# The opening of a gate attention stage placed inside the tail of the cross attention ahead of it

### What is the reference?

```python
x = _layernorm(x + _L0_xattn_ref(x, ctx_2048, ...), axis=-1)
x = _layernorm(x + _L0_ffn_ref(x, ...), axis=-1)

def _L0_ffn_ref(hidden_states, ln1_w, ln2_w, Wq, Wk, Wv, Wo, A, B, W_in_base, W_up_base, W_down):
    # 16 batches of 128 tokens, D = 512, H = 16, R = 16
    def _rmsnorm(x, w):
        v = jnp.mean(x * x, axis=-1, keepdims=True)
        return x * jax.lax.rsqrt(v + EPS) * w
    x = _rmsnorm(hidden_states, ln1_w)
    attn = _attention(x, Wq, Wk, Wv, Wo)          # causal, softmax, 16 heads of 32
    mod = MOD_SCALE * jnp.tanh(attn @ A)
    h = _rmsnorm(residual, ln2_w)
    gate_pre = h @ W_in_base.T + mod * (h @ A) @ B
    ...
```

### What does the change do?

The gate attention now wraps the cross attention: its SBUF and PSUM tiles are placed so that its first part can run while the cross attention ends (above the attention's own tiles, or on tiles of it that are free by then), and it passes an object whose parts are called at given points of the attention's programs. SyncE loads four tiles, the norm weights and two weight matrices at the start of the last round of eight units. VectorE computes the norms of the first four tiles by bn_stats (instead of a square with an accumulator on ScalarE) after unit 5 and splits the q weights; TensorE transposes four tiles within unit 6; VectorE scales and splits them after units 6 and 7 and splits the k weights, and the v weights ahead of the last residual. The high parts of these are taken by VectorE instead of ScalarE. TensorE runs projections 0 to 4 ahead of the last output projection and 5 to 7 behind it. The stage itself starts at tile 4. The input ring has 4 slots instead of 2. The last mixture stage has the same hooks, empty.

```diff
@@ cross attention, SyncE
+                            if lead and last and j > 0:
+                                lead.sync_unit(sp, j)
@@ cross attention, TensorE
                             for st in range(KT):
+                                if lead and last and j == 6 and st == 1:
+                                    pe.wait_ge(max_done, UNITS * 2 * KT)
+                                    lead.transposes(pe)
@@
                         project(B - 2, 0, UNITS * EXPS)
-                        project(B - 1, 1, UNITS * EXPS)
                     if lead:
                         pe.wait_ge(max_done, UNITS * 2 * KT)
                         lead.products(pe)
+                    if PROJ:
+                        project(B - 1, 1, UNITS * EXPS)
+                    if lead:
+                        lead.more_products(pe)
@@ cross attention, VectorE
+                            if lead and last:
+                                if j == 6:
+                                    dve.wait_ge(st_full, (UNITS - RING // 2) * EXPS)
+                                    dve.wait_ge(v_placed, B)
+                                lead.vector_unit(dve, j)
@@
                     for b in range(B - 2, B):
+                        if lead and b == B - 1:
+                            lead.logits(dve)
                         if PROJ:
                             add_residual(b, b, B // 2 - 1, b - B + 2)
-                        if lead and b == B - 1:
-                            lead.logits(dve)
@@ cross attention, GpSimd
+                            if lead and last and j == 6:
+                                lead.power(pool)
@@ gate attention, the new object
+        class Lead:
+            tiles = 4
+            def load(self, sp):
+                for n in range(4):
+                    load(sp, n)
+                sp.dma_start(minus_half[:, :], half_d).then_inc(const_ld, 16)
+                sp.dma_start(ln_w[:, :, :], ln_d).then_inc(const_ld, 16)
+                sp.dma_start(ident[:, :], ident_d).then_inc(ident_ld, 16)
+                load_weights(sp, 0, wq_d)
+                load_weights(sp, 1, wk_d)
+            def sync_unit(self, sp, j):
+                if j == 7:
+                    store_h(sp, 0)
+                    store_h(sp, 1)
+                    load_weights(sp, 2, wv_d)
+            def load_more(self, sp):
+                store_h(sp, 2)
+                store_h(sp, 3)
+                for n in range(4, 8):
+                    load(sp, n)
+            def transposes(self, pe):
+                pe.wait_ge(ident_ld, 16)
+                for n in range(4):
+                    pe.wait_ge(rms_done, n + 1)
+                    for dk in range(DK):
+                        mm = nc.tensor.transpose(turn_ps[:, n, dk * P:(dk + 1) * P], x[:, n, dk * P:(dk + 1) * P],
+                                                 ident[:, :])
+                    mm.then_inc(tr_full, 1)
+            def products(self, pe):
+                pe.wait_ge(h_done, 2)
+                for k in range(5):
+                    if k >= 2:
+                        pe.wait_ge(qk_done, k - 1)
+                    project(pe, k, k % 2)
+            def more_products(self, pe):
+                for k in range(5, BLOCKS):
+                    pe.wait_ge(qk_done, k - 1)
+                    project(pe, k, k % 2)
+            def first_weights(self, dve, which):
+                dve.wait_ge(w_ld[which], 16)
+                nc.vector.tensor_copy(w_hi[:, which, :, :], w_raw[:, which % 2, :, :]).then_inc(w_hi_done, 1)
+                weights_lo(dve, which)
+            def first_tile(self, dve, n):
+                take_x(dve, n, turn_ps[:, n, :])
+                dve.wait_ge(x1_done, n + 1)
+                nc.vector.tensor_copy(x1_hi[:, 0, :, tokens(n)], x1[:, n % 2, :, :]).then_inc(x1_hi_done, 1)
+                x1_low(dve, n)
+            def vector_unit(self, dve, j):
+                if j == 5:
+                    self.statistics(dve)
+                    dve.wait_ge(first_rstd_done, 1)
+                    for n in range(4):
+                        nc.vector.tensor_scalar(x[:, n, :], x[:, n, :], first_rstd[:, n:n + 1], None, ALU.mult
+                                                ).then_inc(rms_done, 1)
+                    self.first_weights(dve, 0)
+                if j == 6:
+                    dve.wait_ge(const_ld, 16 * NCONST)
+                    self.first_tile(dve, 0)
+                    self.first_tile(dve, 1)
+                if j == 7:
+                    self.first_tile(dve, 2)
+                    self.first_tile(dve, 3)
+                    self.first_weights(dve, 1)
+            def logits(self, dve):
+                self.first_weights(dve, 2)
+        attend(Lead())
@@ gate attention, TensorE
-                for n in range(4):
-                    transposes(n)
-                for c in range(AHEAD):
-                    project_first(c)
-                    project_second(c)
-                    if c == AHEAD - 1:
-                        project_v(0)
-                    transposes(c + 4)
-                pe.wait_ge(w_ld[2], 16)
+                project_v(0)
+                transposes(4)
+                transposes(5)
                 pe.wait_ge(w_ld[3], 32)
                 for f in range(DK):
                     for dk in range(DK):
...
                 mm.then_inc(wo_a_full, 1)
+                transposes(6)
                 scores(0)
+                transposes(7)
+                project_first(4)
+                project_second(4)
+                transposes(8)
                 pe.wait_ge(wo_a_done, 1)
                 transpose_max(0)
```

More of the change, by code:

```diff
@@ L757, in gate_attention, with lead_sb @@
         sem, sb = ph.sem, ph.sb
-        w_raw = sb(f"{tag}_w_raw", [P, 2, DK, D])
-        w_hi = sb(f"{tag}_w_hi", [P, 3, DK, D], F32R)
-        w_lo = sb(f"{tag}_w_lo", [P, 3, DK, D], F32R)
+        LEAD, STACKS, V_RAW = 130560, 65536, 81920
+        lead_end = LEAD
+        def lead_sb(name, shape, dt=F32):
+            nonlocal lead_end
+            tensor = ph.sb_at(f"{tag}_{name}", shape, dt, lead_end)
+            lead_end += -(-math.prod(shape[1:]) * 4 // 32) * 32
+            assert lead_end <= 212832
+            return tensor
@@ new lines, in gate_attention @@
+        w_raw = lead_sb("w_raw", [P, 2, DK, D])
+        w_hi = lead_sb("w_hi", [P, 3, DK, D], F32R)
+        w_lo = lead_sb("w_lo", [P, 3, DK, D], F32R)
+        x = lead_sb("x", [P, 4, D])
+        h_t = lead_sb("h_t", [P, 2, DK, P])
+        ident = lead_sb("ident", [P, P])
+        ln_w = lead_sb("ln_w", [P, 2, DK])
+        minus_half = lead_sb("minus_half", [P, 1])
+        first_stats = lead_sb("first_stats", [P, 4, 6])
+        first_mv = lead_sb("first_mv", [P, 4, 2])
+        first_mean = lead_sb("first_mean", [P, 4])
@@ new lines, in gate_attention @@
+        first_rstd = lead_sb("first_rstd", [P, 4])
+        minus_halves = lead_sb("minus_halves", [P, 4])
+        x1_hi = ph.sb_at(f"{tag}_x1_hi", [P, 2, DK, N], F32R, 0)
+        q_t = ph.sb_at(f"{tag}_q_t", [P, 2, DK, N], F32, STACKS // 4)
+        x1_lo = ph.sb_at(f"{tag}_x1_lo", [P, 2, DK, N], F32R, STACKS // 2)
+        k_t = ph.sb_at(f"{tag}_k_t", [P, 2, DK, N], F32, 3 * STACKS // 4)
+        x1 = ph.sb_at(f"{tag}_x1", [P, 2, DK, P], F32, V_RAW)
+        proj_ps, sc_ps, o_ps, misc_ps = ph.ps_shared([(f"{tag}_proj", [P, 2, D]), (f"{tag}_sc", [P, NJ, D]),
+                                                      (f"{tag}_o", [P, D]), (f"{tag}_misc", [P, D])])
@@ new lines, in gate_attention @@
+        (turn_ps,) = ph.ps_shared([(f"{tag}_turn", [P, 4, D])])
+        const_ld = sem(f"{tag}_const_ld")
+        first_step, first_mean_done, first_rstd_done, halves_set, ident_ld = [sem(f"{tag}_{n}") for n in (
+            "first_step first_mean_done first_rstd_done halves_set ident_ld").split()]
+        mask_ld = sem(f"{tag}_mask_ld")
+        w_ld = [sem(f"{tag}_w_ld{i}") for i in range(4)]
+        x_ld = [sem(f"{tag}_x_ld{i}") for i in range(4)]
+        h_stored = [sem(f"{tag}_h_stored{i}") for i in range(2)]
@@ new lines, in gate_attention @@
+        mod_stored = [sem(f"{tag}_mod_stored{i}") for i in range(2)]
+        names = ("ones_done w_hi_done w_lo_done wo_a_full wo_a_done sumsq_done mean_done rstd_done rms_done tr_full "
+                 "x1_done x1_hi_done x1_lo_done h_done qk_full qk_done v_full v_done s1_full max_done mT_full m_step m_ld "
+                 "st_full exp_done o_full sums_full recip_done o_normed mod_full mod_done").split()
+        (ones_done, w_hi_done, w_lo_done, wo_a_full, wo_a_done, sumsq_done, mean_done, rstd_done, rms_done, tr_full,
+         x1_done, x1_hi_done, x1_lo_done, h_done, qk_full, qk_done, v_full, v_done, s1_full, max_done, mT_full, m_step,
+         m_ld, st_full, exp_done, o_full, sums_full, recip_done, o_normed, mod_full, mod_done) = [
+             sem(f"{tag}_{n}") for n in names]
@@ new lines, in gate_attention, with bcast, tokens, wait_x1_free @@
```

(193 more changed lines are left out.)

126 lines of the change are left out of this document (28 added, 98 removed).

### What does the profiler show before the change?

How to read it: one execution, slowest core, us unless ns; L and a number is a source line. 1 busy time by engine, 2 the same in 40 slices (tenths; PEclk the granted TensorE clock), 3 DMA queues, 4 the chain that set the end, 5 groups by cost and what they waited for, 6 DMA issues and landing times. The chain is left out here.

```text
span 3359.4 us, 57603 instructions
## 1 busy us (share of the span) xinstructions
PE 2992.9 (89%) x21843; PEld 1749.4 (52%) x21844; DVE 2108.5 (63%) x2690; ACT 1530.4 (46%) x2642; POOL 926.5 (28%) x1393
## 2 busy tenths in 40 slices
PE   7999979999499959999996999799999997989997
PEld 4444323333266638888884676222222224767785
DVE  4666679997345543544444345899999992661167
ACT  3232328778323223333331333299999985321132
POOL 4444432333100001111110345423333331001154
PEclk9999969999689989999997999799999998899998
DMA  4232525553300033445343122423333333249975
GB/s 123 74 87 80 156 84 155 154 157 109 128 30 28 3 102 121 150 137 168 119 148 103 45 87 68 131 88 99 94 96 92 103 104 97 79 149 376 391 234 179
DMA packets 371013, 413.55 MB, mean 123 GB/s; under 512 B 62561, under 2 KB 247393, under 8 KB 369506
## 3 DMA queue, kind: packets, MB, share of 16 engines
q1 hardware_dynamic: 214672, 253.56, 24.3%
q10 hardware_dynamic: 133538, 99.12, 9.6%
q0 software_dynamic: 22528, 57.19, 5.5%
HBM read 299.82 MB, written 108.92 MB: 122 GB/s over the span
## 5 line engine op out<-in xcount | busy, mean ns | idle before, releaser
L238 DVE TENSOR_REDUCE c_maxes<-c_s 128x2 f32<-128x1024 f32 x768 | 900.0, 1212 | 28.5 <-PE c_s L228 27.1
L515 ACT ACTIVATE c_probs<-c_st 128x512 f32<-128x512 f32 x1536 | 834.4, 597 | 161.2 <-PE c_st L443 149.5
L460 PE MATMUL c_o<-c_probs,c_v_aug 128*32 128x256 f32 x6144 | 496.0, 395 | 47.1 <-ACT c_o_raw L525 29.4
L228 PE MATMUL c_s<-c_k_st,c_q_st 48*128 48x512 bf16 (+1 forms) x1536 | 341.2, 441 | 40.6 <-DVE c_maxes L238 34.1
L443 PE MATMUL c_st<-c_q_st,c_k_st 51*128 51x512 bf16 (+1 forms) x1536 | 320.3, 393 | 6.8 <-DVE c_y L558 5.1
L228 PEld LDWEIGHTS c_s<-c_k_st,c_q_st 48*128 48x128 bf16 (+1 forms) x1536 | 99.7, 127 | 369.5 <-issue 242.5
L460 PEld LDWEIGHTS c_o<-c_probs,c_v_aug 128*32 128x32 f32 x6144 | 124.3, 108 | 317.6 <-issue 212.5
L3031 DVE TENSOR_TENSOR f_w_lo<-f_w_raw,f_w_hi 128x1536 fp32r<-128x1536 f32 x64 | 117.8, 1841 | 105.6 <-ACT f_w_hi L2952 105.5
L443 PEld LDWEIGHTS c_st<-c_q_st,c_k_st 51*128 51x128 bf16 (+1 forms) x1536 | 143.5, 126 | 56.8 <-issue 22.7
L2952 ACT ACTIVATE f_w_hi<-f_w_raw 128x1536 fp32r<-128x1536 f32 x64 | 95.2, 1488 | 89.9 <-PE f_out_ps L2902 62.0
L3098 POOL CAST f_parts<-f_ctx 128x512 bf16<-128x512 f32 x16 | 12.8, 802 | 440.9 <-DMA f_ctx<-in_ctx 440.9
(11 more groups left out here) (412 smaller groups left out, 5962.5 us busy)
## 6 DMA issues: line engine op xcount, KB each, us to landing
f_w_raw<-in_f_win ACTq DMA_DIRECT2D x94, 256.0 KB, 3.1
f_w_raw<-in_f_wup ACTq DMA_DIRECT2D x94, 256.0 KB, 3.4
f_w_raw<-in_f_wdown ACTq DMA_DIRECT2D x94, 256.0 KB, 3.7
c_o_dram<-c_o_raw SPq DMA_DIRECT2D x64, 256.0 KB, 2.5
f_x<-x_dram SPq DMA_DIRECT2D x48, 256.0 KB, 3.6
c_k_dram<-f_parts ACTq DMA_DIRECT2D x96, 128.0 KB, 2.6
c_q_dram<-a_parts SPq DMA_DIRECT2D x96, 128.0 KB, 2.5
c_q_st<-c_q_dram SPq DMA_DIRECT2D x128, 96.0 KB, 2.2
```

The source lines that it names most:

```text
L228: mm = nc.tensor.matmul(s1_ps[:, i, half, :], q_st[r:r + ROWS, s, i, tt * P:(tt + 1) * P], k_st[r:r + ROWS, s, i, :], start=True, stop=True)
L238: nc.vector.tensor_reduce(maxes[:, j % 2, :].rearrange("p (h r) -> p h r", h=2)[:, :, i * KT + tt], s1_ps[:, i, :, :], AX.X, ALU.max).then ...
L460: mm = nc.tensor.matmul(o_ps[32 * h:32 * h + 32, queries], v_aug[:, (j // NG) % NBS, st, head_of(j, h), :], probs[:, (st * 4 + i * 2 + hal ...
L515: nc.scalar.activation(probs[:, e % 8, :], st_ps[:, st_bank(j, e), :], ACT.Exp).then_inc(exp_done, 1)
```

### How long did it take before?

| | before |
|---|---|
| median of 3 runs | 3362.19 us (3357.48 to 3375.92) |
| profiled execution's span | 3359.4 us |
| TensorE matmul busy | 2992.9 us, 89% |
| VectorE busy | 2108.5 us, 63% |
| ScalarE busy | 1530.4 us, 46% |
| GpSimd busy | 926.5 us, 28% |
| gate attention, first to last instruction | about 878 to 1217 us of the span |

### Did it help?

Change in run time: -0.87%.

The changed kernel took 3332.81 us (median of 14 runs, 3315.34 to 3355.47) beside 3363.31 us for the kernel before (14 runs, 3354.37 to 3378.59). The ratio is 0.9913, 95% interval [0.9895, 0.9931]. It is faster by 0.87%, 30.5 us between the medians, where 47 us had been forecast. The profiled execution (3315.34 us, span 3313.6 us) is the fastest of the 14, so it shows a favourable execution; a second trace, near the median, stands with the first experiment.

A forecast was written before the change was run, and what follows sets the result against it. The prediction took a serial hand-over into the gate stage, not any engine's throughput, as the bound. Opening 80 - 29 = 51 us saved, less 4 us for a later start, gives 47 us: 3315 us, range 3303 to 3330.

The forecast's parts named there:

- The main cause of the gain: Gate stage's opening: 25.6 us of preparation and eight projections move into the attention's tail; 80 us become 29, saving 51.
- The late start: Gate stage's start: 2.5 us of transposes and projections around the last output projection delay it to 882.5 us, 4 us late.
- the size of the opening: From the gate stage's new start to the first transposed scores: 28 to 30 us, estimated by row lengths.
- The loop behind: Gate attention's loop after the opening: unchanged, no time gained or lost.
- The forecast's rival: Last unit and gate start: VectorE's splits delay the residual, start waits at half clock; 3350 us, chance of same 0.04.

The follow-up runs named there:

- the first experiment: The changed kernel run again with no edit, for a second trace near its median: 3334.78 us (6 runs, 3329.16 to 3349.04).

### Why the gain came, and why it was smaller than forecast

**The main cause of the gain was right.** The forecast said that the gate stage's opening is a serial chain in which TensorE idles, and that its first part can run inside the attention's tail. This is the main cause of what was measured: the opening shrank from 80.0 to 37.2 us. The eight projections in TensorE's former idle time account for most of the net gain: with them put back behind the barrier, and all else kept, the opening was 19.0 us longer and the kernel took 3355.3 us against 3334.8, so 20.5 us, uncertain by some 10.

**The late start had the right size by luck.** The forecast gave back 4 us because the last output projection would queue behind five early ones, to about 869 us. It ran at 870.71 us, and the stage started at 882.03 us, 3.8 us late. But the queue was not the reason: TensorE had been idle for 1.54 us when the projection's input, a product on GpSimd, was ready at 870.61 us. With no projection ahead of it, in the kernel with the projections put back, it waited in the same way, and the stage started no sooner after the attention's last store (28.0 us, against 27.4). By the rows that product came 4.7 us late. About 2.2 us of this stem from the last unit's later end (the 16 transposes in it cost 2.0 us, forecast 2.5), and 2.0 us from the softmax sums, 16 KB that took 4.1 us to land instead of 2.1 while the stage's two stores and four further tile loads, 1.5 MB, were in flight. The full clock gave 0.95 us back, because the projection took 1.10 us instead of 2.05. No run moves those six transfers, so their share is argued from the rows.

**The step that failed first: the size of the opening.** The forecast summed row lengths to 28 to 30 us for the new opening; it took 37.2, and 36.3 in the trace near the median. The rows it was read from ran at both clocks, and it took the full clock for TensorE. After the barrier TensorE was busy 1.65 us of the 5 us from 885 us on, the granted clock fell to 0.50, and the small products with the output weights took 7.0 us instead of 3.6, projection 8 5.3 us instead of 2.8. With filler matmuls in the waits the clock stayed at 1.00 and the opening took 32.6 us, filler included, so the half clock cost 4 to 5 us net. The kernel's median fell by 8.8 us with them, and by 6.0 us (3326.0 to 3320.0) when the early loads were spread as well. What is left above 29 us is no clock loss. The forecast did not itemise its rows, so which of them it lacked stays open; the traces show that 8.2 us of the opening pass in row maxima, scaling and splits on VectorE and ScalarE, the same with and without filler. The Trainium skill, in "TensorE: Matmul & The Clock Gate", section "HAM oscillation — how this bites in real kernels", says that waits between short bursts of matmuls bring the clock down again and again, in a loop where every step has such a wait. The traces agree: in this opening it stood at 0.50 from 888.2 to 901.8 us and again from 905.2 to 912.1 us, behind the 4.48 us wait, and in the trace near the median it fell three times.

**A cost was put at nothing: the early loads collide with the attention's own transfers.** The forecast took the tail of the attention as free room for 3 MB of loads and counted only engine time there. They went out in one burst. In the trace near the median the attention's 256 KB stores then took 8.1 us to land instead of 3.6, GpSimd stood 10.9 us, VectorE behind it 3.6 us, TensorE 3.05 us, and its clock was 0.50 for about 14 us. That made the stretch up to the stage's start 8.0 us longer than in the fastest run (405.0 against 397.0), and 11.0 us longer than before, the late start included. Four traces have the burst, and three of them this stall; in the fourth, the fastest run, the stores took 5.7 us and VectorE stood 0.77 us. With the tiles and weights loaded at three separate units and nothing else changed against the changed kernel, the wait and the half clock were gone, the stretch took 396.7 us, and the median was 3326.0 us. The Trainium skill, in "DMA: Bandwidth & Descriptors", section "Issuing engines are not separate DMA queues", says that transfers of all engines share the same DMA engines and interleave. The rows agree: the DMA share was 1.02 from 765 to 780 us in the trace near the median, against 0.68 before and 0.75 with the loads spread.

**The loop behind was not unchanged.** The forecast took it as equal. It took 264.6 us in the changed kernel's trace near the median and 261.4 to 264.5 in the four edited ones, against 258.9 before, and 256.0 in that of the fastest run. All hold the same 2435 matmuls there; the mean granted clock is 0.97 in the two traces of before and in that of the fastest run, and 0.94 or 0.95 in the others. Why was not isolated.

**The sum.** Against the first trace of before, the trace near the median has the opening 7.3 us longer than forecast (36.3 against 29), the stretch up to the stage's start 7.0 us (11.0 against 4), the loop 5.7 us and the rest 2.5 us, the last within the scatter of that part (2137 to 2154 us over all traces). Of the 16.5 us by which the gain fell short at the medians (47 - 30.5), removing the burst and the half clock of the opening together recovered 11.2 us: the saving beside the kernel before in the same series was then 41.7 us (3361.7 to 3320.0). That kernel reached 0.9867 [0.9841, 0.9893] of the time before, where the change alone has 0.9913 [0.9895, 0.9931]. The rest fits the 5 us of the loop, by its trace alone.

**The forecast's rival came in part.** It said that VectorE's added work holds up the residual which TensorE waits for in the last unit; this did not come: the residual was added 0.1 us after its product, at 842.01 us. It also said that the new start still waits for its norms and output weights at half clock. That did come, at 1.88 us for the weights, 4.48 us for a split and a granted clock of 0.50, but the opening was only some 8 us longer than forecast for it.

The idea that TensorE's lost rest is paid back as lower clock in the stages behind the gate attention found no support: from the last tanh to the end the changed kernel's traces took 2138.3 and 2144.8 us against 2142.3 and 2138.0 before, and 2137.3 with the projections put back and the rest restored.

### What carries over to other kernels?

Work moved into the tail of a stage brings its loads along: price them against the small transfers that the stage's in-order queues wait for, and spread them, even where all engines have room. Sum a new opening at the clock that its own gaps will grant, not at that of the rows it is read from. Judge one fast profile by a second trace near the median before you explain the rest.

### What did the runs show of the hardware?

- A wait of TensorE of 1.6 to 3.05 us near 780 us stood ahead of a stretch at granted clock 0.50 (1.2 GHz) in all three traces that had it, of about 10 us after a wait of 1.6 us, about 14 us after 3.05 us and about 40 us after 1.8 us, although TensorE was busy nearly all that time. The length of the wait does not tell the loss.
- While 1.5 MB of other transfers were in flight, a 16 KB transfer took 4.1 us to land instead of 2.1, and in the burst of 3 MB 256 KB stores took 5.7 to 8.1 us instead of 3.1 to 4.1.
- In the changed kernel a GpSimd product of 128x512 that began during a VectorE split took 2.84 us instead of 1.25, and the split kept its 2.29 us; a split of 128x2048 that began during such a product took 3.25 us instead of 2.29. In both pairs the one that began second was lengthened:

```profile
829.67 1.86 POOL L670 TENSOR_TENSOR c_o_norm<-c_o_all,c_recip 128x512 f32<-128x512 f32 x1 [2.12 <-DMA c_recip<-c_recip_dram]
...
830.43 3.25 DVE L878 TENSOR_TENSOR g_w_lo<-g_w_raw,g_w_hi 128x2048 fp32r<-128x2048 f32 x1
...
850.92 2.29 DVE L878 TENSOR_TENSOR g_w_lo<-g_w_raw,g_w_hi 128x2048 fp32r<-128x2048 f32 x1
...
851.51 2.84 POOL L670 TENSOR_TENSOR c_o_norm<-c_o_all,c_recip 128x512 f32<-128x512 f32 x1 [3.14 <-DMA c_recip<-c_recip_dram]
```
